# Window attention and a spectral mixture in one launch: small steps moved to other stages and engines

## The chip, the cores and the metric

The kernel runs on one core of a Trainium2 chip. The metric is the device time of one launch in microseconds (us), as the median of several runs.

## What is computed

The input x has 8 images of 128 channels by 56 x 56 pixels (3136 tokens each). Two residual layers follow one another (cut to what matters):

```python
# layer 1: attention over 7x7 windows of 8x8 pixels; each window attends to the 4 best windows
xn = (x - mean_c(x)) / sqrt(var_c(x) + 1e-6)
q, k, v = split(windows(xn) @ W_qkv + b_qkv)
r_idx = top_k(q.mean(window) * SCALE @ k.mean(window).T, 4)
o = softmax(q * SCALE @ k[r_idx].T) @ v[r_idx]             # 8 heads of 16
x = x + (o + depthwise3x3(v)) @ W_o + b_o
# layer 2: 16 spectral filters, by transforms of padded length, mixed over four prefixes of the tokens
t = layernorm(tokens(x))
for i, frac in enumerate((1, 2, 4, 8)):
    outs[i] = pad(conv_by_fft(t[:T // frac], phi) @ (sigma ** 0.25 * M_phi[i]) + short_conv(t, M_u[i]))
y = softmax(log_weights + gumbel)
w = one_hot(argmax(y)) - y + y
out = tokens(x) + sum_i(outs[i] * w[i])
```

## The kernel before

The kernel is written engine by engine, with semaphores set by hand; the order of the code on each engine is the order of its queue. SP's queue issues the DMAs. Five stages follow each other.

**Attention and forward transform** (`attention_and_dft`, L151 to L742), once for each image, all engines one after another in the same pattern. A part of it is the *row loop* (L461 to L481): for each of 7 rows of windows, TensorE forms q (L466), k (L467), v (L476) and then the value tokens, `vtok`, as four matmuls whose weights are pairs of windows of `xn` (L479). ScalarE evicts q twice (L601) and v once into `vpad` (L604). VectorE evicts k (L692) and adds the bias row `bvrow` to the value tokens (L707, four instructions a row). Then the *window loop* (49 windows): scores (L412), maxima (L661), exponentials (L578), transposes (L424, L587), values (L440). It starts when the last value tokens are written (`vt_done`). The projection, the second norm, transposes of tokens (L510) and the *forward transform* (L521, 16 matmuls evicted by VectorE at L734 and ScalarE at L622 in turn) end the image; its last step writes the spectra to DRAM.

**Preparation** (`filter_and_product`, first block, L835 to L1009). It starts behind a barrier of all engines. SP loads 4 tables of filters, 14 small tables, and then the matrices in eight parts `m` of 16 *units* (`mat`, `matu`, two buffers, so that part m waits for the units of part m-2; the code calls 8 x 8 = 64 matrix units with 8 units for each part). TensorE first transforms the filters to `lags` (L887). SP stores these to DRAM in another layout (L860), **waits for the store** (L861), and loads them back as `lagt` (L862); matrices of part 2 and later stand behind this wait on SP's queue. GpSimd repeats `lagt` six times into `lagr` (L874, L876). VectorE and ScalarE work out the mixture weights (`soft`, `col`, `prefix`, L925 to L986) and scale the selectors `sel` and `selu`, for which the first unit waits. A unit is four matmuls into one bank (L905, L906), and is split into three bf16 levels by ScalarE and VectorE in turn: `hi` (L940, ScalarE), `rest` (L993, VectorE), `mid` (L946, ScalarE), and the last write (L1009, VectorE). 14 lag units (L918) are laid between the last 35 matrix units. `psb` has 8 banks, so TensorE is up to 8 units ahead.

**Product loop** (second block, L1051 to L1354): 50 chunks of two frequencies. Its first act is SP's load of the first spectra, `xin` and `join` (L1056, L1057), for which the first matmuls wait (L1129); filters are generated (L1149) and multiplied (L1157), and products are stored to DRAM.

**Inverse transform** (`inverse_and_store`, L1357 to L1455). SP loads the products of image 0 (16 DMAs into `yin`, L1386), the table `idft` (L1397), the products and tokens of images 1 and 2, and then for each later image b: the products of b, the store of image b-3, a wait for that store, the tokens of b. TensorE waits for `idft` and for all 16 pieces of an image, then does 8 groups of 8 matmuls (L1435). VectorE folds (L1447, L1448) and adds the result to the tokens (L1454, four pieces), and the image is stored in one DMA (L1393).

Of the kernel before, what the change touches and what calls it, by code (L numbers as in the profile page):

```python
# [17 lines left out]
F32 = mybir.dt.float32  # L18
# [132 lines left out]
def attention_and_dft(nc, x_d, wqkv_d, bqkv_d, lepe_w_d, lepe_b_d, wo_d, bo_d, cst, x2_d, spec_d, route_d):  # L151

    with ExitStack() as ctx:
# [29 lines left out]
        bvrow = sb("bvrow", [C, C])  # L183
        lw = sb("lw", [C, 9])
        ident = sb("ident", [C, C])
        centre_mat = sb("centre_mat", [C, C])
# [30 lines left out]
        passed, v_copied = sem("passed"), sem("v_copied")  # L217
# [34 lines left out]
        with nc.Block() as block:  # L252
            @block.sync
            def _(sp):
                for s in (x2_stored, route_stored, *u_stored):
                    sp.sem_inc(s, 16 * FREE)
                def load_image(b):
# [11 lines left out]
                    (bvrow[:], bqkv_d[2 * C:3 * C].partition_broadcast(C)),  # L269
# [7 lines left out]
                assert len(loads) == 16  # L277
# [42 lines left out]
            def _(pool):  # L320
# [4 lines left out]
                pool.wait_ge(consts_loaded, 16 * 16)  # L325
# [51 lines left out]
            def _(pe):  # L377
                pe.wait_ge(consts_loaded, 16 * 16)
                pe.wait_ge(ready0, 10)

                def norm_step(b, which, k):
# [15 lines left out]
                    if k >= 2:  # L397
# [6 lines left out]
                        last.then_inc(spread_ready, 1)  # L404

# [47 lines left out]
                def whole_image(b, final):  # L453
# [6 lines left out]
                    for k in range(NW):  # L460
# [12 lines left out]
                        if k >= 2:  # L473
                            pe.wait_ge(v_done, 7 * b + k - 1)
                            pe.wait_ge(vt_done, 28 * b + 4 * k - 4)
                        nc.tensor.matmul(ps[:, p + 4, 0:ROW], wqkv[:, 2 * C:], by_image(xk), start=True, stop=True).then_inc(vv_ready, 1)  # L476
                        for i in range(0, NW, 2):
                            win = xk[:, i * WT:min(i + 2, NW) * WT]
                            last = nc.tensor.matmul(ps[0:win.shape[1], p + 5, i // 2 * C:(i // 2 + 1) * C], win, wqkv[:, 2 * C:],  # L479
                                                    start=True, stop=True)  # L480
                        last.then_inc(vv_ready, 1)  # L481
# [54 lines left out]
            def _(act):  # L536
                act.wait_ge(consts_loaded, 16 * 16)
# [52 lines left out]
                def whole_image(b, final):  # L590
# [4 lines left out]
                    for k in range(NW):  # L595
# [7 lines left out]
                        act.wait_ge(vv_ready, 14 * b + 2 * k + 1)  # L603
                        nc.scalar.activation(vpad[:, 1 + k * WS:1 + (k + 1) * WS, 1:1 + HW],  # L604
                                             ps[:, 4 + 2 * (k % 2), 0:ROW].rearrange("p (r c) -> p r c", r=WS), ACT.Identity,
# [27 lines left out]
            def _(dve):  # L633
# [3 lines left out]
                dve.wait_ge(consts_loaded, 16 * 16)  # L637
# [50 lines left out]

                def whole_image(b, final):
                    for k in range(NW):  # L690
# [12 lines left out]
                        dve.wait_ge(vv_ready, 14 * b + 2 * k + 2)  # L703
                        for odd in range(2):
                            n, half = (NW + 1 - odd) // 2, slice(odd * WT, (odd + 1) * WT)
                            for eo in range(2):
                                nc.vector.tensor_tensor(heads_of(vtok[:, k * NW + odd:k * NW + odd + 2 * n - 1:2, eo, :], eo),  # L707
                                                        heads_of(ps[half, 5 + 2 * (k % 2), 0:n * C].rearrange("p (w c) -> p w c", w=n), eo),
                                                        heads_of(bvrow[half, :].unsqueeze(1).to_broadcast([WT, n, C]), eo), ALU.add).then_inc(vt_done, 1)
# [19 lines left out]
                    for q in range(NGROUP):  # L729
# [5 lines left out]
                        if not final and LAG <= q < LAG + NW + 2:  # L735
                            norm_step(b + 1, 0, q - LAG)
# [757 lines left out]
```

## Time and profile before

| | us |
| --- | --- |
| median of 3 runs | 3322.06 (3320.74 to 3326.9) |
| the profiled execution | 3321.8 |
| its span, first to last instruction | 3320.0 |
| TensorE busy | 3075.7 (93%) |
| VectorE busy | 2258.7 (68%) |
| ScalarE busy | 1978.3 (60%) |
| GpSimd busy | 862.2 (26%) |
| mean granted TensorE clock | 0.966 of full |

By the times of the instructions the stages lie at: attention and forward transforms 0 to 1920, preparation 1921 to 2070, product loop 2070 to 3105, inverse transform 3105 to 3320. A row of the timeline gives start, duration, engine and line, and in brackets the time that the engine sat idle before it and what ended that.

### The profile page before, as it was taken

How to read it: one execution, taken by the hardware profiler on the slowest of the kernel's cores; microseconds unless marked ns; L12 is line 12 of the kernel's file. 1: busy time of each engine (PE TensorE's matmuls, PEld its weight loads, DVE VectorE, ACT ScalarE, POOL GpSimd, SP SyncE). 2: the span in 40 equal slices, each digit the busy share in tenths (PEclk: the TensorE clock that was granted, in tenths of full speed). 3: DMA queues.
4: the chain of work that ended last, by engine and by line, in shares of the span. 5: the costliest groups of instructions: out<-in, count | busy, mean ns of one | idle time of the engine just before them, and what ended most of it. 6: DMA issues, size and time to landing. Idle time of an engine off the chain costs nothing. (4 is left out here: it accounts for less than half of the span.)

```text
span 3320.0 us, 150314 instructions
## 1 busy us (share of the span) xinstructions
PE 3075.7 (93%) x63836; PEld 2357.6 (71%) x63836; DVE 2258.7 (68%) x4158; ACT 1978.3 (60%) x4218; POOL 862.2 (26%) x2722
## 2 busy tenths in 40 slices
PE   6999999989989989989999957999999999999798
PEld 3765756756747747747657613888888888888697
DVE  4876867867867858768768668666666666666344
ACT  4866866856857848748758646555555555555210
POOL 2632623513504506405316210111111111111000
PEclk9999999999999999999999977999999999999899
DMA  1221221221221222122122172233333333332697
GB/s 36 49 68 57 48 69 55 49 71 50 49 85 38 47 79 47 39 84 49 50 73 49 54 129 51 76 86 86 86 86 86 86 88 91 86 93 80 160 255 237
DMA packets 209763, 261.51 MB, mean 79 GB/s; under 512 B 28585, under 2 KB 187637, under 8 KB 200635
## 3 DMA queue, kind: packets, MB, share of 16 engines
q1 hardware_dynamic: 209083, 251.77, 27.8%
q8 instruction: 509, 8.34, 1.1%
q14 instruction: 171, 1.40, 0.2%
HBM read 122.23 MB, written 78.08 MB: 60 GB/s over the span
## 5 line engine op out<-in xcount | busy, mean ns | idle before, releaser
L1317 DVE COPY gf<-psb 128x512 f32<-128x512 f32 x800 | 515.7, 686 | 322.7 <-PE psb L1149 313.9
L578 ACT ACTIVATE shared<-ps,nmax 128x256 f32<-128x256 f32 x1568 | 614.4, 474 | 183.6 <-DVE nmax L661 183.6
L1256 ACT ACTIVATE gf<-psb 128x512 f32<-128x512 f32 x800 | 435.1, 595 | 442.1 <-PE psb L1149 441.8
L661 DVE TENSOR_REDUCE nmax<-ps 128x2 f32<-128x512 f32 x784 | 505.1, 685 | 167.9 <-PE ps L412 167.3
L335 POOL COPY ksel<-kT 128x64 f32 x1568 | 316.2, 243 | 658.5 <-DVE kT L692 629.7
L1149 PEld LDWEIGHTS psb<-vcur,ms 114*128 114x128 bf16 x12800 | 401.1, 98 | 77.8 <-issue 75.9
L1149 PE MATMUL psb<-vcur,ms 114*128 114x64 bf16 x12800 | 444.9, 193 | 7.8 <-issue 7.6
L424 PE MATMUL ps<-ident,shared 128*128 128x128 f32 x3136 | 438.5, 284 | 6.2 <-ACT probT L587 5.3
L424 PEld LDWEIGHTS ps<-ident,shared 128*128 128x128 f32 x3136 | 343.8, 143 | 140.5 <-issue 133.3
L347 POOL COPY vsel<-vtok 64x256 f32 x784 | 324.7, 439 | 429.9 <-PE ps L440 425.5
L587 ACT ACTIVATE probT<-ps 128x512 f32<-128x512 f32 x784 | 431.2, 618 | 3.2 <-PE ps L424 3.2
L1157 PE MATMUL psb<-gf,ux 128*32 128x128 f32 x12672 | 431.5, 276 | 1.2 <-issue 1.1
L412 PE MATMUL ps<-ksel,shared 32*128 32x256 f32 x3136 | 369.3, 435 | 24.6 <-DVE vtok L707 12.4
L1157 PEld LDWEIGHTS psb<-gf,ux 128*32 128x32 f32 x12672 | 323.5, 109 | 26.2 <-issue 2.3
L674 DVE SCALAR_TENSOR_TENSOR xn<-vpad,lw,xn 128x448 f32<-128x448 f32 x448 | 283.5, 633 | 4.0
L440 PE MATMUL ps<-probT,vsel 128*32 128x64 f32 x12544 | 261.0, 222 | 1.3 <-issue 0.6
L440 PE MATMUL ps<-probT,spar 128*32 128x64 f32 x12544 | 254.2, 219 | 4.8 <-issue 3.9
L412 PEld LDWEIGHTS ps<-ksel,shared 32*128 32x128 f32 x3136 | 201.9, 186 | 71.6 <-issue 30.9
L1104 POOL COPY ux<-ux 128x512 f32<-128x512 f32 x50 | 30.7, 613 | 821.6 <-DVE ux L1301 821.6
L440 PEld LDWEIGHTS ps<-probT,vsel 128*32 128x32 f32 x12544 | 195.7, 109 | 67.6 <-issue 66.9
L678 DVE RECIPROCAL rinv<-ps 128x64 f32<-128x64 f32 x392 | 215.0, 549 | 15.8 <-PE ps L440 15.5
L440 PEld LDWEIGHTS ps<-probT,spar 128*32 128x32 f32 x12544 | 209.1, 110 | 7.2 <-issue 6.9
(131 smaller groups left out, 3662.2 us busy)
## 6 DMA issues: line engine op xcount, KB each, us to landing
vsel<-vtok SPq DMA_DIRECT2D x784, 64.0 KB, 1.9
spectrum_scratch<-shared SPq DMA_DIRECT2D x32, 792.0 KB
product_scratch<-zst SPq DMA_DIRECT2D x99, 256.0 KB, 3.3
xin<-spectrum_scratch SPq DMA_DIRECT2D x49, 512.0 KB, 5.4
mix<-const_part_join_dram SPq DMA_DIRECT2D x49, 512.0 KB, 5.0
yin<-product_scratch SPq DMA_DIRECT2D x48, 384.0 KB
xs<-in_x_dram SPq DMA_DIRECT2D x8, 1568.0 KB, 6.7
x_scratch<-xs SPq DMA_DIRECT2D x8, 1568.0 KB, 5.3
```

What stands on the lines that cost most here:

```text
L335: last = nc.gpsimd.tensor_copy(ksel[:, u, j * WT:(j + 1) * WT], kT[:, bass.ds(n * WT, WT)])
L347: last = nc.gpsimd.tensor_copy(vsel[0:WT, u, j // 2].rearrange("p e c -> p (e c)"), vtok[:, bass.ds(routed[j], 1)].rearrange("p a e c -> p ...
L412: nc.tensor.matmul(ps[:, hp, 0:TOPK * WT], qz[rows, w].rearrange("p s t -> p (s t)"), ksel[rows, w % NBUF, :], start=True, stop=True).then ...
L424: last = nc.tensor.transpose(ps[:, 4 + a, (2 * h + kt) * C:(2 * h + kt + 1) * C], prob[:, w % 2, 2 * a + h, kt * C:(kt + 1) * C], ident[:])
L440: last = nc.tensor.matmul(ps[rows, 6 + w % 2, total * WT:(total + 1) * WT], spar[:, eo, :] if total else vsel[:, u, kt, eo, rows], probT[: ...
L578: nc.scalar.activation(prob[:, w % 2, hp, :], ps[:, hp, 0:TOPK * WT], ACT.Exp, bias=nmax[:, w % 2, hp:hp + 1]).then_inc(exp_done, 1)
L587: nc.scalar.activation(probT[:, w % 2, 2 * a:2 * a + 2].rearrange("p a b c -> p (a b c)"), ps[:, 4 + a, :], ACT.Copy).then_inc(t_evac1 if ...
L661: nc.vector.tensor_reduce(nmax[:, w % 2, 2 * a:2 * a + 2], ps[:, 2 * a:2 * a + 2, 0:TOPK * WT], AX.X, ALU.max, negate=True).then_inc(max_d ...
L1149: last = nc.tensor.matmul(ps[:, 2 + blk % 4, 64 * e:64 * e + 64], ms[:, odd, 8 * blk + e, :], vcur[:, z, odd, :], start=True, stop=True)
L1157: last = nc.tensor.matmul(ps[32 * g:32 * g + 32, 6 + f, i * C:(i + 1) * C], turned(z, f, jl, 2 * odd + c), gf[:, odd, f * 2 * JL + 2 * jl ...
L1256: nc.scalar.activation(dst, src, ACT.Copy).then_inc(g_evac1, 1)
L1317: nc.vector.tensor_copy(dst, src).then_inc(g_evac0, 1)
```

## The change

Seven edits are made together:

1. Value tokens are transposes: ScalarE evicts v a second time, with its bias, to `vwin`; TensorE transposes that (`tokens`), one row later than before; VectorE copies the result instead of adding a bias row (`spread_tokens`). v is formed in window order, and `vpad` is written through a rearranged view. `bvrow` and its load go.
2. The mixture weights are worked out in the last image's forward transform: 13 small loads at the kernel's start, three small ScalarE instructions ahead of its evictions, 24 small VectorE instructions after its even evictions.
3. In the preparation SP loads part 0 of the matrices first, then `part` and the filters, then part 1. `matu` is cleared in two halves.
4. The filter transform moves behind the first four units on TensorE, VectorE and ScalarE.
5. `lagr` is written by ScalarE in 7 groups, each ahead of a matrix unit (23, 28, ... 53), instead of by GpSimd in two instructions.
6. The first two loads of spectra are issued at the end of the preparation's SP queue; `idft` is loaded at the start of the product loop.
7. The inverse transform of image 0 goes tile by tile, each with a semaphore of its own, and the last image is stored in four pieces as they are ready.

```diff
-                (bvrow[:], bqkv_d[2 * C:3 * C].partition_broadcast(C)),
+                small = [(lg[:, 0, :], logw_d.partition_broadcast(C)), ...]     # 13 loads, weights_loaded
...
+                def tokens(b, k):
+                    if k >= 2:
+                        pe.wait_ge(vt_done, 28 * b + 4 * k - 4)
+                    pe.wait_ge(vwin_done, 7 * b + k + 1)
+                    for i in range(0, NW, 2):
+                        win = vwin[:, k % 2, i * WT:min(i + 2, NW) * WT]
+                        last = nc.tensor.transpose(ps[0:win.shape[1], 5 + 2 * (k % 2), i // 2 * C:(i // 2 + 1) * C], win, ident[:])
+                    last.then_inc(vt_ready, 1)
...
-                        nc.tensor.matmul(ps[:, p + 4, 0:ROW], wqkv[:, 2 * C:], by_image(xk), start=True, stop=True).then_inc(vv_ready, 1)
-                        for i in range(0, NW, 2):
-                            win = xk[:, i * WT:min(i + 2, NW) * WT]
-                            last = nc.tensor.matmul(..., win, wqkv[:, 2 * C:], start=True, stop=True)
-                        last.then_inc(vv_ready, 1)
+                        nc.tensor.matmul(ps[:, p + 4, 0:ROW], wqkv[:, 2 * C:], xk, start=True, stop=True).then_inc(vv_ready, 1)
+                        if k >= 1:
+                            tokens(b, k - 1)
+                    tokens(b, NW - 1)
...
+                        nc.scalar.activation(vwin[:, k % 2, :], ps[:, 4 + 2 * (k % 2), 0:ROW], ACT.Identity, bias=bv[:]).then_inc(vwin_done, 1)
+                    if final:
+                        act.wait_ge(weights_loaded, 16 * 13)
+                        nc.scalar.activation(col[:, 0:1], sig[:], ACT.Sqrt).then_inc(ssig, 1)
+                        act.wait_ge(ssig, 1)
+                        nc.scalar.activation(col[:, 1:2], col[:, 0:1], ACT.Sqrt).then_inc(ssig, 1)
+                        act.wait_ge(smx, 1)
+                        nc.scalar.activation(soft[:, 1, :], soft[:, 0, :], ACT.Exp, bias=col[:, 2:3], accum_out=col[:, 3:4]).then_inc(sma, 1)
...
                             nc.vector.tensor_copy(ustage[:, s % 2, q % 4, :], ps[0:NFA, q % 2, :]).then_inc(u_evac0, 1)
+                            if final:
+                                mixture_weights(q // 2)
...
-                    for dst, src in filters:
-                        sp.dma_start(dst, src).then_inc(filters_loaded, 16)
...
+                        sp.dma_start(mat[0:64, m % 2, :], mp_d[:, cols]).then_inc(mat_loaded[m % 2], 16)
+                        sp.dma_start(mat[64:128, m % 2, :], mm_d[:, cols]).then_inc(mat_loaded[m % 2], 16)
+                        if m < 2:
+                            sp.wait_ge(matu_zeroed, m + 1)
+                        sp.dma_start(matu[0:12, m % 2, :], mu_d[:, cols]).then_inc(mat_loaded[m % 2], 16)
+                        if m == 0:
+                            sp.dma_start(part[:], cst["part"]).then_inc(loaded, 16)
+                            for dst, src in filters:
+                                sp.dma_start(dst, src).then_inc(filters_loaded, 16)
                         if m == 1:
                             sp.wait_ge(lag_staged0, 2)
                             sp.wait_ge(lag_staged1, 2)
                             ...                                                # lag store, wait, lagt load: as before
+                    load_spectra(sp, 0, 0)
+                    load_spectra(sp, 1, 1)
...
+                        if u == 4:
+                            pe.wait_ge(filters_loaded, 16 * 4)
+                            pe.wait_ge(phi_ready, 2)
+                            ...                                                # the four lag matmuls (L887)
+                            pe.wait_ge(lag_staged0, 2)
+                            pe.wait_ge(lag_staged1, 2)
...
+                            k = order[u][1] - (FROM - 6)
+                            if is_matrix(u) and k >= 0 and k % EVERY == 0 and k // EVERY < NG:
+                                if k == 0:
+                                    act.wait_ge(lag_loaded, 16)
+                                replicate(k // EVERY)
...
-                for lo, hi in ((0, 96), (96, GT * NQ)):
-                    sp.dma_start(idft[lo:hi]...).then_inc(idft_in, 16)
-                for b in range(NIMG - NZ, NIMG):
+                for b in range(NIMG - NZ, NIMG - 1):
                     store(b)
+                b = NIMG - 1
+                for lo, hi, i in REACH:
+                    sp.wait_ge(x3_done, 4 * b + 4 - i)
+                    sp.dma_start(out_d[b, :, lo:hi], x2[:, b % NZ, lo:hi]).then_inc(stored[b % NZ], 16)
...
+                for anti in range(2):
+                    for i, (odd, im, g0, g1) in enumerate(tiles_of(anti)):
+                        pe.wait_ge(tile_in[anti][i], 32)
+                        for r in range(RI):
+                            last = part(0, r, anti, i, (g1 - g0) * NQ)
```

## Rows read from the trace of the kernel before

**Rows 1.** Timeline of TensorE: value tokens of a row, and a window's transposes.
```profile
1705.26 1.19 PE L479 MATMUL ps<-wqkv,xn 128*128 128x128 f32 x8
1706.39 1.02 PE L466 MATMUL ps<-xn,wqkv 128*128 128x448 f32 x2
...
1738.14 1.09 PE L424 MATMUL ps<-ident,shared 128*128 128x128 f32 x8
1739.16 0.65 PE L440 MATMUL ps<-probT,vsel 128*32 128x64 f32 x32
```

**Rows 2.** Timeline at the end of the row loop, VectorE and TensorE.
```profile
1720.42 1.41 DVE L707 TENSOR_TENSOR vtok<-ps,bvrow 64x256 f32<-64x256 f32 x4 [1.09 <-PE ps L479]
1721.94 0.71 PE L412 MATMUL ps<-ksel,shared 32*128 32x256 f32 x8 [1.55 <-DVE vtok L707]
```

**Rows 3.** TensorE by microsecond among transposes (L510): busy, clock, DMA.
```profile
1896.00:1897.00 1.00, 1.00 (x8) 0.58 0.00 0
1897.00:1898.00 1.00, 1.00 (x12) 1.00 0.00 0
```

**Rows 4.** Timeline: an eviction of the last forward transform by VectorE.
```profile
1904.67 0.69 DVE L734 COPY shared<-ps 99x512 f32<-99x512 f32 x1 [1.19 <-PE ps L521]
```

**Rows 5.** Timeline of the preparation: the chain through its stall.
```profile
1929.87 4.35 PE L887 MATMUL psb<-phix,dftb 98*99 98x304 f32 x8 [14.58 <-POOL phix L872]
...
1934.75 0.31 SPq L860 DMA_DIRECT2D lag_scratch<-lags  x1
...
1960.94 0.46 SPq L862 DMA_DIRECT2D lagt<-lag_scratch  x1
...
1965.58 8.27 POOL L874 COPY lagr<-lagt 64x9504 f32<-64x9504 f32 x1 [35.85 <-DMA lagt<-lag_scratch]
...
1965.92 8.47 DVE L1009 SCALAR_TENSOR_TENSOR ms<-mid,part,rest 114x512 bf16<-114x512 bf16 x1
...
1972.02 1.07 PE L905 MATMUL psb<-mat,selm 128*32 128x512 f32 x3 [15.14 <-DMA matu<-in_L_ffn_M_u_dram]
...
1974.01 0.60 ACT L940 ACTIVATE hi<-psb 114x512 bf16<-114x512 f32 x1 [7.34 <-PE psb L906]
...
1976.61 0.75 DVE L993 SCALAR_TENSOR_TENSOR rest<-hi,part,psb 114x512 f32<-114x512 bf16 x1
```

**Rows 6.** Preparation: stretch, length, each engine, clock, DMA share, GB/s.
```profile
1921.00:1941.00 20.00, 4.35 (x8) 2.15 (x8) 5.00 (x27) 2.93 (x7) 4.33 (x4) 0.50 0.86 175
1941.00:1961.00 20.00, 15.54 (x128) 4.00 (x128) 15.42 (x24) 13.14 (x24) 0.00 (x0) 0.91 0.99 28
```

**Rows 7.** Timeline of a unit in the steady rhythm, and a short one.
```profile
1952.96 0.58 ACT L940 ACTIVATE hi<-psb 114x512 bf16<-114x512 f32 x1
1953.93 0.63 ACT L946 ACTIVATE mid<-rest 114x512 bf16<-114x512 f32 x1 [0.40 <-DVE rest L993]
...
1954.66 0.75 DVE L993 SCALAR_TENSOR_TENSOR rest<-hi,part,psb 114x512 f32<-114x512 bf16 x1
...
2067.79 0.28 ACT L946 ACTIVATE mid<-rest 114x96 bf16<-114x96 f32 x1 [0.31 <-DVE rest L993]
```

**Rows 8.** Timeline of the start of the product loop.
```profile
2069.78 0.40 SPq L1056 DMA_DIRECT2D xin<-spectrum_scratch  x1
...
2075.76 3.78 PE L1129 MATMUL psb<-join,xin 128*128 128x128 f32 x16 [17.23 <-DMA join<-const_join_dram]
```

**Rows 9.** Timeline of TensorE and VectorE in the inverse transform.
```profile
3125.49 109.32 PE L1435 MATMUL psc<-idft,yin 100*128 100x197 f32 x640 [23.91 <-DMA idft<-const_idft_dram]
...
3260.65 23.40 PE L1435 MATMUL psc<-idft,yin 100*128 100x197 f32 x128 [3.45 <-DMA yin<-product_scratch]
3285.82 23.40 PE L1435 MATMUL psc<-idft,yin 100*128 100x197 f32 x128 [1.76 <-DMA yin<-product_scratch]
...
3310.52 3.87 DVE L1454 SCALAR_TENSOR_TENSOR x<-y,prefix,x 128x392 f32<-128x392 f32 x4
```

**Rows 10.** Busy time in the inverse transform's first part, same columns.
```profile
3105.00:3188.00 83.00, 62.51 (x362) 62.51 (x363) 26.55 (x52) 7.39 (x22) 0.00 (x0) 0.86 0.96 242
```

More of the change, by code:

```diff
@@ L182, in attention_and_dft @@
         qscale = sb("qscale", [C, 2])
-        bvrow = sb("bvrow", [C, C])
+        vwin = sb("vwin", [C, 2, ROW])
         lw = sb("lw", [C, 9])
         ident = sb("ident", [C, C])
+        lg = sb("lg", [C, 2, 4])
+        soft = sb("soft", [C, 8, 4])
+        col = sb("col", [C, 8])
+        sig = sb("sig", [C, 1])
+        own = sb("own", [C, 8])
         centre_mat = sb("centre_mat", [C, C])
@@ L276, in _ @@
                     sp.dma_start(dst, src).then_inc(consts_loaded, 16)
-                assert len(loads) == 16
+                assert len(loads) == 15
+                small = [(lg[:, 0, :], logw_d.partition_broadcast(C)), (lg[:, 1, :], gumbel_d.partition_broadcast(C)),
+                         (own[:], cst["own_variant"]), (sel[:].rearrange("p a b -> p (a b)"), cst["sel"]), (selu[:], cst["sel_u"])]
+                small += [(sig[16 * i:16 * i + 16, :], sigma_d.unsqueeze(1)) for i in range(8)]
+                assert len(small) == 13
+                for dst, src in small:
+                    sp.dma_start(dst, src).then_inc(weights_loaded, 16)
                 def gather_values(b, w):
@@ new lines, in spread_tokens @@
+                def spread_tokens(b, k):
+                    dve.wait_ge(vt_ready, 7 * b + k + 1)
+                    for odd in range(2):
+                        n, half = (NW + 1 - odd) // 2, slice(odd * WT, (odd + 1) * WT)
+                        for eo in range(2):
+                            nc.vector.tensor_copy(heads_of(vtok[:, k * NW + odd:k * NW + odd + 2 * n - 1:2, eo, :], eo),
+                                                  heads_of(ps[half, 5 + 2 * (k % 2), 0:n * C].rearrange("p (w c) -> p w c", w=n), eo)).then_inc(vt_done, 1)
@@ L702, in whole_image @@
                             nc.vector.max_index(topi[:], top[:], logit[:]).then_inc(topk_step, 1)
[L703 to L709, printed above, removed]
+                        if k >= 1:
+                            spread_tokens(b, k - 1)
+                    spread_tokens(b, NW - 1)
                     dve.wait_ge(v_done, 7 * b + 7)
@@ L1063, in store @@
                         sp.dma_start(prod_d[row:row + NQ].rearrange("q p e -> p q e"), zst[:, f * NQ:(f + 1) * NQ]).then_inc(z_stored[f], 16)
-                load(0, 0)
-                load(1, 1)
                 load_mix(0)
                 load_mix(1)
+                for lo, hi in ((0, 96), (96, GT * NQ)):
+                    sp.dma_start(idft[lo:hi].rearrange("p a i n -> p (a i n)"), cst["idft"][lo:hi]).then_inc(idft_in, 16)
                 sp.wait_ge(xc_ready, 2)
-                load(2, 0)
+                load_spectra(sp, 2, 0)
                 for p in range(0, NCH // 2 - 2):
@@ L1074, in _ @@
                         sp.wait_ge(xc_ready, 2 * ch + 2)
-                        load(ch + 2, (z + 1) % 2)
+                        load_spectra(sp, ch + 2, (z + 1) % 2)
                         store(ch - 1)
@@ L1079, in _ @@
                 sp.wait_ge(xc_ready, 2 * ch + 2)
-                load(ch + 2, 1, LAST)
+                load_spectra(sp, ch + 2, 1, LAST)
                 store(ch - 1)
@@ L1364, in sem @@
             return ctx.enter_context(nc.semaphore(name))
-        idft = sb("idft", [GT * NQ, 2, 4, NH])
         yin = sb("yin", [GT * NQ, NZ, 2, 4, RI * C])
```

223 lines of the change are left out of this document (104 added, 119 removed).

## The prediction

> **What bounds the kernel now.** I read the views in this order: the page's 40 slices (TensorE at 9 tenths nearly throughout, with a dip where the preparation lies), the waits of TensorE (which of its pauses are long), the timeline around each of those pauses, and busy time by stretch for the share of the DMA engines. The reader should see three kinds of time. In the row loop, the window loop and the product loop TensorE is busy without a gap and only its own instructions count. In the preparation it is mostly the pair ScalarE and VectorE that counts, and a long wait on SP's queue. In the inverse transform the DMA engines are busy for 0.96 of the first 83 us, at 242 GB/s, while TensorE still works [rows 10]. The working is made against the profiled execution: 3321.8 us, of which 3320.0 is the span; the median of the runs is 0.3 us above it.
>
> **Edit 1, value tokens as transposes.** Four product matmuls take 1.13 us from their start to that of the next instruction; four transposes of the same widths in the window loop take 1.02 us [rows 1]. So a row costs TensorE between 0 and 0.11 us less; I take 0.11, since the shape is the same, 0.8 us for seven rows. ScalarE gets one more eviction a row; its three took 2.0 us of a row of 3.5, so a fourth of some 0.6 us is covered by TensorE. VectorE copies instead of adding, same shapes and source: nothing. The tail of the loop changes: now the last tokens are formed right after the last v, and VectorE needs 1.41 us for their four evictions, after which the first scores start at once [rows 2]. After the change two token groups follow the last v. The first is ready about 1.0 us before the second; VectorE takes 1.41 us for it, so the last group's eviction starts 0.4 us later than TensorE's end would allow. The second group also needs `vwin` of the last row, which is ready some 0.3 us before TensorE gets to it. Net 0.8 - 0.5 = 0.3 us earlier for each image, 8 images: **-2.1 us**. Ends: no gain from the transposes, +0.5 x 8 = +4; a full 0.2 us a row (the weight loads alone), -9.
>
> **Edit 2, mixture weights.** In the first 20 us of the preparation VectorE's 27 instructions take 5.0 us, some 0.19 us each [rows 6]; 24 of them move. In the last forward transform VectorE idles 1.19 us ahead of an eviction [rows 4], and no step has more than six small instructions (1.15 us), so they fit. On ScalarE the exponential waits for VectorE's first step and holds back the first odd eviction, for which TensorE's fourth matmul waits: about 0.7 us once. **+0.7 us**, between 0 and 2. What it frees is the first unit, which waited for the selectors until 1941; what becomes of that is next. The 13 loads at the kernel's start stand on SP's queue before nothing that is due.
>
> **Edits 3 and 4, order of the preparation.** This is the largest step, and I give it almost nothing. Before, units 0 to 15 ran from 1941 on, and unit 16 had to wait for part 2 of the matrices: TensorE had idled 15.14 us for that DMA when it started at 1972.02 [rows 5]. That load stands on SP's queue behind the wait for the lag store, issued at 1934.75 and done at 1960.94 [rows 5]. So the chain that sets the stage is: filters, lag transform, store, lag load and part 2, unit 16. Units 0 to 15 lie beside it, and starting them 12 us earlier gives only more waiting at unit 16.
> What does the chain do? Call the stage's start 0 (1920.9). Before, the store was issued at 13.9. Now the filters (1.06 MB) follow 1.1 MB of matrices: 2.2 MB at the 175 GB/s of the first 20 us [rows 6], 12.4 us, and some 1 us more by the start-up of a DMA, 13.3. GpSimd's reordering 1.0, the transform 4.35 us at the low clock [rows 5], the last copy 0.5: issued at 19.1, 5.2 us later. But before, 2.2 MB of matrices were issued just ahead of the store, and the engines had 3.5 MB to move by 1941 (175 GB/s over 20 us) [rows 6]; only then does the rate fall to 28 GB/s with the engines at 0.99, which is the store in pieces of 76 bytes. So of the store's 26.2 us about 19.8 are its own. Now nothing is queued ahead of it at 19.1 + 2: it ends at 40.9, against 40.0 before. The rest of the chain, 11.1 us to unit 16, is the same. **+0.9 us.** Ends: the filters 3 us earlier, -3; or the store takes its whole 26.2 us from its issue, +5.3.
>
> **Edit 5, lags by ScalarE.** GpSimd's 8.27 us copy ran beside a VectorE instruction that took 8.47 us instead of 0.75 [rows 5]: VectorE stood still. Yet most of that was under the wait for unit 16, whose `hi` started at 1974.01; its `rest` could have started at 1974.6 and started at 1976.61 [rows 5]. **-2.0 us** and not -8.
> The ScalarE copies: 0.63 us for 512 elements, 0.28 for 96 [rows 7], so 0.84 ns an element and 0.2 fixed. A group is 16 x 96 = 1536 and 16 x 18 = 288 elements: 1.44 + 0.38 = 1.8 us of the queue. ScalarE leads: `hi` ends at 1953.54 and its `rest` starts at 1954.66 [rows 7], a lead of 1.1 us. It can't lead more, since `mid` waits for `rest`. So of each 1.8 us VectorE, which sets the rhythm, loses 0.7; six groups, and the short seventh nothing: **+4.4 us**. The spare 0.40 us a unit [rows 7] can't be saved up. Ends: 0 (if the queue absorbs it) and +15 (twice the time an element).
>
> **Edit 6, spectra early.** SP issued the first spectra at 2069.78 and the first matmuls of the loop started at 2075.76, released by that DMA [rows 8]. With the data there they start some 0.1 us behind the barrier: **-5.9 us**. The low clock follows the restart as before. `idft` at the loop's start is 0.63 MB in front of loads that are due 20 us later: nothing.
>
> **Edit 7, the inverse transform.** TensorE idled 23.91 us until `idft` had landed, at 3125.49 [rows 9]. By tiles it can start near 3109, and image 0 would be done 14 us earlier. But the images come at the pace of the DMA engines. From image 3 on SP's cycle is products, store, wait for the store, tokens: 6.3 MB an image, and TensorE starts image 7 25.17 us after image 6, waiting for its products both times [rows 9]; an image's matmuls take 21.8 us at full clock. With the engines at 0.96 from the start [rows 10], the products of image 4 come when the bytes ahead of them have passed, whatever TensorE does, and TensorE's lead is waited away by then. What stays are the bytes of `idft` that no longer pass here: 0.63 MB at 250 GB/s, **-2.5 us**. Ends: 0, and -14 if TensorE's lead held.
> The last image is now stored in four pieces. After VectorE's last instruction (3314.4) [rows 9] 5.6 us remain of the span, the store of 1.6 MB. The last piece is half of it, and the others start while VectorE still works (its four instructions take 3.87 us): I take a quarter off, **-1.4 us**, between 0 and -2.5.
>
> **Sum.** -2.1 + 0.7 + 0.9 - 2.0 + 4.4 - 5.9 - 2.5 - 1.4 = -7.9 us: 3313.9 in terms of the profiled execution, 3314.2 of the median. I say **3314**.
>
> **Rivals.**
> (a) *The inverse transform is not bound by the DMA engines*: TensorE's lead of 14 us holds to the end. For it: TensorE is busy in all but some 12 us after its start; against: the waits for products in the last images and the share of 0.96. Then -11.5 us more: 3302.5. Chance 0.10.
> (b) *The store takes its 26 us from its issue*, whatever is queued ahead, so the later lag transform is paid in full: +4.4 on the forecast, 3318.5. For it: its length is set by small pieces; against: the rates before and after 1941. Chance 0.13.
> (c) *ScalarE needs twice the time an element* for the broadcast copy (runs of 16 and of 3). Six groups lose 2.5 us instead of 0.7: +11, so 3325, **slower than before**. The change turns from gain to loss where a group takes over 3.1 us. Against: GpSimd did the same pattern at 0.87 ns an element [rows 5]. Chance 0.06.
> (d) *Transposes do not hold TensorE's clock up.* After the last v two groups of transposes and a pause of 2 us follow; if the clock falls in them, the second group and the first scores run at half: 1.0 + 0.7 us an image, 8 images, +14: 3328. Against: among L510's transposes, with nothing else on TensorE, the clock rose from 0.50 to 1.00 [rows 3]. Chance 0.04. The Trainium skill, "TensorE: Matmul & The Clock Gate", section "Part 4: PE-mode transpose", says that transposes do not count as busy for the clock; by that rule this rival would be the outcome, and this trace speaks against it.
> (e) *The early spectra do not help*, since the block's barrier or something else holds the first join: 3320. Chance 0.05.
> The forecast, with every mechanism as told and sizes that may be off by some 4 us in sum, has 0.62.
>
> **Range and chances.** The forecast alone spans 3308 to 3320. Taking in (b) above and most of the way to (a) and (c): 3302 to 3323. About 0.2% of this time, 6.6 us, is what a measurement of this kernel can tell from no change. Faster than 3315.4: 0.62 x 0.65 + (a) 0.10 + a little of (b) = 0.53. Slower than 3328.6: half of (d) and the far end of (c), 0.05. The rest, 0.42, is within.
>
> **What would show it.** In the profile after: TensorE waits at unit 16 again, longer than 15 us (more like 25), released by part 2's DMA; the lag store is issued near 19 us into the preparation and takes 21 to 22 us, not 26 (if 26, rival b). No VectorE instruction of 8 us there, but seven pairs of ScalarE copies of 1.4 and 0.4 us, each followed by a wait of VectorE of 0.7 us (rival c: 2.8 and 0.6). The loop's first join follows the barrier at once. In the inverse transform TensorE starts some 16 us earlier, but waits for products from image 1 or 3 on, and its last image starts only 2.5 us earlier relative to the stage's start (rival a: no such waits). Per image the first scores come 0.3 us earlier after the row loop's start; the clock at the tokens stays 1.00 (rival d). The forecast is wrong in its main step if unit 16 starts much before 50 us into the preparation.

## The result, and the profile after

| | before | after |
| --- | --- | --- |
| median, us | 3321.4 (3316.61 to 3326.9, 4 runs) | 3281.36 (3280.11 to 3287.41, 4 runs) |
| ratio, 95% interval | | 0.9884, 0.9869 to 0.99 |
| span of the profiled execution, us | 3320.0 | 3278.4 |
| forecast | | 3314, range 3302 to 3323 |

The changed kernel is faster by 40 us by the medians (38 by the ratio) where 8 were forecast; the time lies far below the range. The table cuts both spans at the same places: the first load of the preparation on SP's queue, the first join matmul of the product loop, the first load of products. It gives, for each edit's place, what the prediction had.

| stretch | before | after | difference | forecast |
| --- | --- | --- | --- | --- |
| row loop, 8 images (L458 to the first scores) | 217.6 | 183.1 | -34.5 | -2.1 |
| window loop, 8 images | 1200.9 | 1207.9 | +7.0 | 0 |
| rest of the attention stage, last transform in it | | | -2.7 | +0.7 |
| preparation, to the first join | 154.9 | 153.5 | -1.4 | -2.6 |
| product loop | 1029.2 | 1027.2 | -2.0 | 0 |
| inverse transform | 215.1 | 207.0 | -8.1 | -3.9 |

(Forecast of the preparation: +0.9 - 2.0 + 4.4 - 5.9. The rest of the attention stage takes 499.5 to 509.7 us in the fourteen profiled executions of all the kernels here, so its -2.7 is no more than scatter.) Nearly the whole surprise is in the row loop. First the page's busy time, in which TensorE has 37.1 us less than before, then TensorE's timeline through a row and the end of the row loop (start, duration, engine, line, operands, records, and the idle time before it with what ended that):

```profile
PE 3038.6 (93%) x63612; PEld 2326.7 (71%) x63612; DVE 2250.3 (69%) x4158; ACT 2018.6 (62%) x4288; POOL 853.7 (26%) x2721
```

```profile
1438.01 0.92 PE L495 MATMUL ps<-xn,wqkv 128*128 128x448 f32 x2
1438.76 0.60 PE L423 MATMUL ps<-ident,vwin 128*128 128x128 f32 x4
1439.20 0.92 PE L486 MATMUL ps<-xn,wqkv 128*128 128x448 f32 x2
...
1453.21 0.63 PE L423 MATMUL ps<-ident,vwin 128*128 128x128 f32 x4 [0.38 <-ACT vwin L623]
1455.83 0.71 PE L432 MATMUL ps<-ksel,shared 32*128 32x256 f32 x8 [1.99 <-DVE vtok L763]
```

From the start of the four transposes to the next instruction 0.44 us pass, against 1.13 before [rows 1]. The q matmul behind them (L486) runs to the next in 0.75 us instead of 0.86, so a row takes 2.69 us instead of 3.48, and seven rows about 5.4 us less. The end gives some of it back: the wait for `vtok` ahead of the first scores is 1.99 us against 1.55 [rows 2], as the prediction said it would be; a wait of 0.38 for `vwin` is new; and another 0.3 us is that no instruction follows right behind the last two groups, so that their whole duration (0.60 and 0.63 us) shows. The row loop of an image measures 22.52 us against 26.84.

In the preparation (timeline of all engines, the chain through its stall):

```profile
1905.80 0.63 POOL L945 COPY phix<-phi 98x512 f32<-98x512 f32 x1 [11.49 <-DMA lagw<-const_lag_join_dram]
1907.25 4.34 PE L957 MATMUL psb<-phix,dftb 98*99 98x304 f32 x8 [2.08 <-POOL phix L946]
1912.12 0.31 SPq L931 DMA_DIRECT2D lag_scratch<-lags  x1
1933.24 0.46 SPq L933 DMA_DIRECT2D lagt<-lag_scratch  x1
1944.23 1.08 PE L972 MATMUL psb<-mat,selm 128*32 128x512 f32 x3 [18.95 <-DMA matu<-in_L_ffn_M_u_dram]
...
1955.94 1.52 ACT L992 ACTIVATE lagr<-lagt 64x1536 f32<-64x1536 f32 x1
1957.36 0.43 ACT L994 ACTIVATE lagr<-lagt 64x288 f32<-64x288 f32 x1
1958.31 0.75 DVE L1035 SCALAR_TENSOR_TENSOR rest<-hi,part,psb 114x512 f32<-114x512 bf16 x1 [0.76 <-ACT hi L1012]
...
2044.18 2.04 PE L1163 MATMUL psb<-join,xin 128*128 128x128 f32 x8 [11.30 <-PEq L907]
```

The stage starts at 1890.66. The store of the lags is issued 21.5 us into it (13.9 before [rows 5]) and takes 21.1 us (26.2 before). TensorE again waits at unit 16, for part 2's DMA. Six groups of copies are each followed by a VectorE wait of 0.76 us. The first join follows the barrier without waiting for a DMA; before, it stood 5.98 us behind SP's load [rows 8].

Timeline of the inverse transform (TensorE, VectorE, SP), and below it busy time by stretch (stretch, length, PE, weight loads, DVE, ACT, POOL, clock, DMA share, GB/s):

```profile
3075.83 24.32 PE L1464 MATMUL psc<-idft,yin 100*128 100x197 f32 x128 [8.50 <-DMA yin<-product_scratch]
3104.16 66.86 PE L1464 MATMUL psc<-idft,yin 100*128 100x197 f32 x384 [4.01 <-DMA yin<-product_scratch]
3172.73 23.40 PE L1464 MATMUL psc<-idft,yin 100*128 100x197 f32 x128 [1.70 <-DMA yin<-product_scratch]
3198.63 21.73 PE L1464 MATMUL psc<-idft,yin 100*128 100x197 f32 x128 [2.50 <-DMA yin<-product_scratch]
3223.51 23.40 PE L1464 MATMUL psc<-idft,yin 100*128 100x197 f32 x128 [3.15 <-DMA yin<-product_scratch]
3247.81 21.73 PE L1464 MATMUL psc<-idft,yin 100*128 100x197 f32 x128 [0.90 <-DMA yin<-product_scratch]
...
3270.85 3.87 DVE L1498 SCALAR_TENSOR_TENSOR x<-y,prefix,x 128x392 f32<-128x392 f32 x4
3271.51 3.58 SPq L1446 DMA_DIRECT2D out_dram<-x  x4
```

```profile
3082.00:3165.00 83.00, 78.99 (x459) 78.68 (x458) 35.15 (x70) 9.78 (x29) 0.00 (x0) 0.96 0.97 252
```

TensorE starts 4.4 us into the stage instead of 20.6 and then waits for products five more times, down to the last image. The DMA engines are as full as before, 0.97 against 0.96 [rows 10]. This window begins 10.6 us into its stage and that of [rows 10] at its start; at the same place (10.6 to 93.6 us) the kernel before has 0.95 and 247 GB/s, and over the first 83 us the changed kernel has 0.96 and 245, so the 252 is no sign of a higher rate. The last image starts 176.4 us into the stage, against 180.9 [rows 9].

### The profile page after: what moved, and what is told of

Its sections match the earlier page's. It is cut to its first block and busy times, and to the rows that moved or that the text cites. A ratio compares the mean times of both kernels' runs of the same rounds, so it can differ in the third digit from the quotient of the medians.

```text
span 3278.4 us, 149972 instructions
## 1 busy us (share of the span) xinstructions
PE 3038.6 (93%) x63612; PEld 2326.7 (71%) x63612; DVE 2250.3 (69%) x4158; ACT 2018.6 (62%) x4288; POOL 853.7 (26%) x2721
## 5 line engine op out<-in xcount | busy, mean ns | idle before, releaser
L705 DVE RECIPROCAL rinv<-ps 128x64 f32<-128x64 f32 x392 | 215.1, 549 | 15.3 <-PE ps L460 15.0
```

## The experiments

They ran as three groups, each beside the kernel before on the same chip. A change of a few us lies within the scatter of the times there, so the stage lengths of each profiled execution (us, cut as above) decide:

| kernel | ratio, 95% | row loop, an image | window loop | prep. to join | inverse |
| --- | --- | --- | --- | --- | --- |
| before | 1 | 26.84 | 1200.9 | 154.9 | 215.1 |
| changed | 0.9884 | 22.52 | 1207.9 | 153.5 | 207.0 |
| e1 | 0.9922, 0.9893 to 0.9952 | 22.51 | 1207.8 | 156.2 | 213.1 |
| e2 | 0.9981, 0.9966 to 0.9997 | 26.83 | 1206.7 | 154.8 | 202.9 |
| e3 | 0.9997, 0.9982 to 1.0013 | 27.05 | 1217.3 | 153.9 | 204.5 |
| e4 | 0.9986, 0.997 to 1.0001 | 26.84 | 1206.3 | 156.3 | 206.0 |
| f1 | 0.9874, 0.9851 to 0.9897 | 22.52 | 1199.6 | 152.4 | 205.3 |
| f2 | 0.9882, 0.9859 to 0.9905 | 22.52 | 1200.8 | 153.0 | 208.7 |
| f3 | 0.9868, 0.9846 to 0.989 | 22.52 | 1202.7 | 148.3 | 205.7 |
| f4 | 0.9869, 0.9837 to 0.9901 | 22.52 | 1208.4 | 145.1 | 205.0 |
| g1 | 0.9883, 0.9861 to 0.9905 | 22.52 | 1215.9 | 150.1 | 204.5 |
| g2 | 0.9868, 0.9844 to 0.9891 | 22.52 | 1217.7 | 143.6 | 204.5 |
| g3 | 0.9878, 0.9854 to 0.9901 | 22.52 | 1212.1 | 153.1 | 207.0 |
| g4 (changed again) | 0.9899, 0.988 to 0.9919 | 22.52 | 1210.1 | 153.6 | 205.7 |

No edit touches the window loop, and it takes 1200 to 1218 us, both within the runs whose attention stage has the changed kernel's code (f1 1199.6, g2 1217.7): the +7.0 in the table of the result belongs to the single executions, at least in its main part. The row loop repeats to 0.01 us an image from the second image on (the first one takes 1.7 to 3.2 us more), the preparation to about 1.5 and the inverse transform to about 2.

### Where the 35 us of the row loop come from (e1 to e3)

**e1**: the kernel before with edit 1 alone (`vwin`, `tokens`, `spread_tokens`, the window order of v).

> The kernel before with edit 1 alone (value tokens as transposes). Theory P (four transposes take one pass each, 0.44 us a row in place of 1.13): the row loop is 4.3 us shorter in each image, 8 images, 35 us, and the total is 27 to 36 us below the kernel before (less if the window loop gives some back). Theory of the prediction (transposes cost what products cost): 2 us below. Rival O (the other edits made the attention stage faster, say the loads at its start): no change here.

**e2**: the changed kernel with edit 1 undone.

> The changed kernel with edit 1 undone, all others kept. Theory P: 27 to 36 us above the changed kernel, so 6 to 14 us below the kernel before. Rival O: as fast as the changed kernel. The preparation and the inverse transform should look as in the changed kernel.

**e3**: the changed kernel, its order and waits kept, with a product in the place of the transpose:

```diff
-                        last = nc.tensor.transpose(ps[...], win, ident[:])
+                        last = nc.tensor.matmul(ps[...], win, ident[:], start=True, stop=True)
```

> The changed kernel with the four transposes written as ordinary products with the identity: same operands, same order, same waits, same evictions; only the transpose mode is off. Theory P (passes): eight matmul records a row instead of four, some 0.5 to 0.7 us more a row, 56 rows, 28 to 39 us above the changed kernel. Rival Q (the gain comes from the order: tokens a row later, v in window order, bias by ScalarE): no more than 3 us above it.

Measured: 3296.77 us for e1, 3315.06 for e2 and 3324.84 for e3, the kernel before at 3325.0 beside them. Edit 1 alone brings 28 us by the medians, and the change without it 10. By stages e1 has the whole gain in the row loop (22.51 us an image), and e2 none. e3 settles which part of edit 1 brings it. Its timeline of TensorE in a row:

```profile
1477.92 1.19 PE L423 MATMUL ps<-ident,vwin 128*128 128x128 f32 x8
1479.04 1.02 PE L486 MATMUL ps<-xn,wqkv 128*128 128x448 f32 x2
```

The same four operations on the same data leave 8 records and take 1.12 us, as the products before did, and the row loop takes 27.05 us, 0.2 more than before. So the new order of the row loop, the fourth ScalarE eviction and the copy in place of the addition bring nothing; the gain is the transpose itself. The groups of TensorE's instructions by line say the same by their counts. Before, L424 and L479:

```profile
L424 PE MATMUL ps<-ident,shared 128*128 128x128 f32 x3136 | 438.5, 284 | 6.2 <-ACT probT L587 5.3 <-issue 0.7
L479 PE MATMUL ps<-wqkv,xn 128*128 128x128 f32 x448 | 66.8, 280 | 0.0
```

and after, L423:

```profile
L423 PE MATMUL ps<-ident,vwin 128*128 128x128 f32 x224 | 33.8, 274 | 3.0 <-ACT vwin L623 3.0
```

4 products x 7 rows x 8 images are 224, and L479 has 448 records: two for each f32 product. L424 stands in a loop over `h` and `kt` (two values each), called twice a window: 8 transposes x 49 windows x 8 images are 3136, one record each. After the change the 224 transposes leave 224 records.

### What the inverse transform gains, and from what (e4, f1, f2)

**e4**: the kernel before with edit 7 and the early load of `idft` alone.

> The kernel before with edit 7 and the early load of idft alone. In the changed kernel the inverse transform took 207.0 us in place of 215.1. Theory: 8 us below the kernel before (4.5 from the start of the last image, 1.7 from its clock, 1.9 from the last store). By the prediction's terms 3.9 below.

**f1**: the changed kernel; image 0 waits for all its tiles before its first matmul:

```diff
-                        pe.wait_ge(tile_in[anti][i], 32)
+                        if anti == 0 and i == 0:
+                            for an2 in range(2):
+                                for i2 in range(4):
+                                    pe.wait_ge(tile_in[an2][i2], 32)
```

> The changed kernel, but TensorE waits for all pieces of image 0 before its first matmul of the inverse transform. Theory D (the stage is set by the DMA engines): TensorE starts some 13 us later and the total moves by no more than 1.5 us. Rival (a) of the prediction (TensorE's lead holds): some 10 us above the changed kernel.

**f2**: the changed kernel, the last image in one store:

```diff
-                for b in range(NIMG - NZ, NIMG - 1):
+                for b in range(NIMG - NZ, NIMG):
                     store(b)
-                b = NIMG - 1
-                for lo, hi, i in REACH:
-                    sp.wait_ge(x3_done, 4 * b + 4 - i)
-                    sp.dma_start(out_d[b, :, lo:hi], x2[:, b % NZ, lo:hi]).then_inc(stored[b % NZ], 16)
```

> The changed kernel with the last image stored in one DMA. Theory: from the end of VectorE's last instruction to the end 5.6 us again in place of 3.7, so 1.9 us above the changed kernel; by the prediction's term 1.4.

Measured: e4 3320.39 us beside 3325.0; f1 3269.9 and f2 3276.0 beside 3312.18. The old form of the stage takes 215.1 and 213.1 us (before, e1); the new one, in ten executions without f1 and f2, 202.9 to 207.0, mean 205.3. That is 8.8 us less. f1's TensorE starts 13 us later than the others, and this is its timeline:

```profile
3081.33 153.73 PE L1464 MATMUL psc<-idft,yin 100*128 100x197 f32 x896 [21.37 <-DMA yin<-product_scratch]
3236.99 23.40 PE L1464 MATMUL psc<-idft,yin 100*128 100x197 f32 x128 [1.93 <-DMA yin<-product_scratch]
```

Seven images run without a wait, the eighth starts 173.0 us into the stage, no later than elsewhere, and the stage takes 205.3 us. The early start by tiles is worth nothing that shows: TensorE's lead is waited away, as the prediction held against its rival (a).

The 8.8 us lie in four places.

- *Up to SP's first load of tokens behind the wait for a store*, the stage takes 83.5 and 82.4 us in the old form and 77.2 to 82.6, on average 79.0, in the new: 3.9 less. Up to there the DMA engines move 20.1 MB in the old form and 19.5 in the new, which lacks `idft`. At the old rate (240 and 244 GB/s) that is 2.5 us. The other 1.4 are a rate of 236 to 252 GB/s, which scatters around the old one.
- *From there to the start of the last image* it is 1.3 us less, which is within the scatter of the start (172.3 to 176.4 us in the new form).
- *The last image* runs in 21.6 to 21.7 us in all ten new executions (granted clock 1.00, 2.4 GHz), and in 23.40 in before and e1 (0.93, so a part of it at 1.2 GHz): 1.7 less. The edits do not ensure it: f1 and f2 have 23.40 too, and so has the last image but one of the changed kernel (3223.51). What decides between the two is open.
- *The four pieces*: from VectorE's last end to the end of the span 5.6 us pass in the three executions with one store (before, e1, f2) and 3.7 to 3.8 with four, 1.9 less.

So 2.5 and 1.9 us are tied to the edits; the other 4.4 are not shown to be theirs. The medians can't tell: e4's interval reaches from nothing to 10 us.

### The preparation (f3, f4, g1 to g4)

**f3**: the changed kernel with `lagr` written by GpSimd in two instructions, as before.

> The changed kernel with lagr written by GpSimd in two instructions again. Theory of the prediction: six waits of 0.75 us on VectorE go (4.5 us), and some 2 us come back since GpSimd's 10.4 us run beside VectorE when the stall at unit 16 ends: 2 to 3 us below the changed kernel. Rival L (the whole of GpSimd's time falls on VectorE): 4 to 6 us above it.

**f4**: the changed kernel, part 2 of the matrices ahead of the wait for the store of the lags:

```diff
                         if m == 1:
...
+                        if m == 2:
                             sp.wait_ge(lag_stored, 16)
                             sp.dma_start(lagt[...], lag_d...).then_inc(lag_loaded, 16)
```

> The changed kernel, but SP issues part 2 of the matrices right after the lag store, before it waits for that store (the reload of the lags comes behind part 2). Theory C (unit 16 waits for the queue behind the store's wait): unit 16 starts some 5 us earlier in the preparation, and the total is 4 to 6 us below the changed kernel. Rival (the DMA engines are as busy either way): within 1 us of it.

Measured: f3 3268.67 us, f4 3273.16, beside 3312.18. f3's preparation takes 148.3 us and not 153.5. GpSimd and VectorE there:

```profile
1934.32 8.29 POOL L948 COPY lagr<-lagt 64x9504 f32<-64x9504 f32 x1 [29.21 <-DMA lagt<-lag_scratch]
```

```profile
1942.85 0.75 DVE L1029 SCALAR_TENSOR_TENSOR rest<-hi,part,psb 114x512 f32<-114x512 bf16 x1 [12.75 <-ACT hi L1006]
1943.51 1.29 DVE L1045 SCALAR_TENSOR_TENSOR ms<-mid,part,rest 114x512 bf16<-114x512 bf16 x1
```

The copy ends at 1942.61, and VectorE has nothing to do before 1942.85, since unit 16 has not come. Only the small second copy costs some 0.5 us. From unit 16's `rest` to the first join f3 takes 93.8 us, the changed kernel 97.3 (the other 1.7 us of the 5.2 are a unit 16 that came earlier): ScalarE's copies cost about what was forecast, but there was next to nothing left to save by them. e1 and e4, with the old preparation, have unit 16 late too (TensorE starts it 54.7 and 54.8 us into the stage) and show no VectorE instruction over 1.07 us; the 2.0 us of the one profiled execution before [rows 5] belonged to a unit 16 that TensorE started 3.6 us earlier, at 51.1.

f4 gets unit 16 earlier: TensorE starts it 45.2 us into the stage instead of 53.6, although SP needs 10.72 us to issue the load. SP and TensorE:

```profile
1923.76 10.72 SPq L919 DMA_DIRECT2D mat<-in_L_ffn_M_phi_plus_dram  x1
```

```profile
1946.38 1.07 PE L973 MATMUL psb<-mat,selm 128*32 128x512 f32 x3 [15.81 <-DMA matu<-in_L_ffn_M_u_dram]
```

The preparation takes 145.1 us, the shorter wait passed on in full. That shows the last link of the chain on which edits 3 and 4 were costed: unit 16 waits for a load that stands behind the wait for the store.

**g1**: the changed kernel, each group of `lagr` in three ScalarE instructions at three units in a row. **g2**: g1 and f4 together. **g3**: f3 and f4 together. **g4**: the changed kernel again.

```diff
-                            if is_matrix(u) and k >= 0 and k % EVERY == 0 and k // EVERY < NG:
+                            if is_matrix(u) and k >= 0 and k % EVERY < 3 and k // EVERY < NG:
-                                replicate(k // EVERY)
+                                replicate(k // EVERY, k % EVERY)
```

> The changed kernel, with the copy of the lags cut smaller: each group of five frequencies is copied by three ScalarE instructions ahead of three consecutive matrix units (768, 768 or 576, and 288 elements) in place of two ahead of one unit (1536 and 288). In the profile after, each of the six full groups takes 1.5 + 0.4 us of ScalarE at once and is followed by a wait of VectorE of 0.76 us, while ScalarE waits 0.40 us a unit for VectorE in the steady rhythm. Theory H (the loss is a matter of the size of one piece: ScalarE leads by 1.1 us and a unit gives back 0.40): the waits of 0.76 us vanish and the preparation, from the first load of a matrix to the first join, takes 149.0 us in place of 153.5. Rival (the spare time of ScalarE is a dead time that no other instruction can use, so that every us of copying is paid): it stays at 153.5 or grows by the fixed cost of seven more instructions, 1.4 us, to 154.9.

> The changed kernel with the smaller copies of the run before and, besides, part 2 of the matrices issued on SP's queue ahead of the wait for the lag store instead of behind it. With part 2 ahead alone the preparation took 145.1 us. Theory I (the two waits, of TensorE for part 2 and of VectorE behind the copies, lie one after the other on the path): the gains add, and it takes 140.6 us, 8.4 + 4.5 below 153.5. Rival (the cover of the one is the other: with unit 16 earlier, lagt or its copies are late for the first lag unit): the preparation stays at 143 to 145 us, and TensorE shows a wait for ScalarE's lagr.

> The changed kernel with lagr written by GpSimd in two instructions, as in the kernel before, and part 2 of the matrices issued ahead of the wait for the lag store. With GpSimd alone, in the changed order, its 8.29 us copy ran inside TensorE's wait for part 2 and the preparation took 148.3 us, 5 less than the changed kernel's. Theory J (the collision with VectorE is only hidden by that wait): with unit 16 at 45 us, the copy runs from 45 to 53.5 us into the stage, a VectorE instruction of 5 to 8 us shows, and the preparation takes 146 us, above the 140.6 of the run before. Rival (VectorE is not held at all, the 8.47 us of the kernel before had another cause): no long VectorE instruction, and 140.6 us.

> The changed kernel itself, on the same chip as the three runs before, to set them against it. All theories: the ratio to the kernel before is near 0.988; row loop 22.52 us an image; preparation 152.4 to 154.8 us as in the five runs that share its code; inverse transform 203 to 207 us. The window loop, whose code no edit touches, took 1200.9 to 1208.4 us for eight images over these runs; if it is a matter of the single execution it lies in that range again.

Measured, beside 3324.71: g1 3285.66 (6 runs), g2 3283.4 (5), g3 3284.42 (5), g4 3289.92 (6). In g1 ScalarE goes like this:

```profile
1969.12 0.63 ACT L1022 ACTIVATE mid<-rest 114x512 bf16<-114x512 f32 x1 [0.40 <-DVE rest L1039]
1969.66 0.85 ACT L995 ACTIVATE lagr<-lagt 64x768 f32<-64x768 f32 x1
1970.42 0.57 ACT L1016 ACTIVATE hi<-psb 114x512 bf16<-114x512 f32 x1
```

VectorE has no wait behind any group, and from unit 16's `rest` to the first join 93.4 us pass instead of 97.3: the loss was the size of a piece. The whole preparation is 150.1 us, with unit 16's `rest` at 56.7 us into the stage. g2 has the same 93.4 us behind a `rest` at 50.2 and takes 143.6 us, not 140.6. No wait for `lagr` shows; 2.4 of the 3 us are that unit 16 came later than in f4 (TensorE starts it at 47.6 us, against 45.2; SP's issue took 12.32 us). g3 shows the collision again:

```profile
1951.05 8.35 POOL L949 COPY lagr<-lagt 64x9504 f32<-64x9504 f32 x1 [35.46 <-DMA lagt<-lag_scratch]
```

```profile
1951.62 0.75 DVE L1030 SCALAR_TENSOR_TENSOR rest<-hi,part,psb 114x512 f32<-114x512 bf16 x1 [10.82 <-ACT hi L1007]
1952.28 7.66 DVE L1046 SCALAR_TENSOR_TENSOR ms<-mid,part,rest 114x512 bf16<-114x512 bf16 x1
1960.05 0.75 DVE L1030 SCALAR_TENSOR_TENSOR rest<-hi,part,psb 114x512 f32<-114x512 bf16 x1
```

From unit 16's `rest` to the join it takes 100.7 us, 7.3 more than g2, and the preparation 153.1, more than the 146 expected: with the cover gone, GpSimd's copy costs almost its full length, and unit 16's `rest` came at 52.4 besides. So edit 5 as it was made gains 3.4 us where unit 16 comes early (g3 against f4, 100.7 and 97.3) and loses 3.5 where it comes late, as it does in the changed kernel (f3 against it, 93.8 and 97.3). In the profiled execution of the kernel before the collision cost 2.0 us, less than the copies, and in e1 and e4 next to nothing.

g4 gives 3285.7 to 3291.62 us in six runs, g2 3273.18 to 3284.03 in five: g2 is the faster of the two, by 6.5 us of the medians (10 by the preparations). f3 and g2 have the lowest ratios, 0.9868 both, but the intervals of the changed kernel and of all the f and g runs overlap, so the ratios alone rank nothing.

## Why the prediction was wrong

**Edit 1: the step that failed.** "four transposes of the same widths in the window loop take 1.02 us [rows 1]", hence 0 to 0.11 us a row. The row says x8, and so does the product's row beside it, but they don't count the same thing. Its 1.02 us are for eight transposes, 0.13 us each; four products are eight records and 1.13 us. With the right count the same row gives 0.51 us for four transposes, 0.62 us less a row, 4.3 for seven; less the 0.5 for the end that is 3.8 an image, 31 for eight. Measured: 4.32 an image, 34.5 in all. What the corrected sum leaves out partly cancels: the transposes take 0.44 us, and the q matmuls of six rows are 0.11 us shorter, while the end costs 1.1 us instead of 0.5. The evidence was in [rows 1]: L466 is one matmul and has x2. The end bound of 0.2 us a row fell with it; it should have been some 0.6, half of the time of the four products.

The wait for the last tokens was sized rightly, +0.44 us where 0.4 was forecast, but in part by luck. It comes from the spacing of the last two token groups, forecast as 1.0 us of transposes and measured as 0.98 (1452.23 to 1453.21): 0.60 of transposes and 0.38 of the new wait for `vwin`. That wait was forecast as covered by 0.3 us, for a TensorE that takes 1.02 us over the group ahead; it takes 0.60.

The clock (rival d) did not fall among the transposes: it is 1.00 (2.4 GHz) in the 2 us around the last group and in the pause behind it. It falls to 0.50 (1.2 GHz) only after TensorE has idled 2 us for `vtok` and issued the first scores, and goes the same way in the kernel before (1.00, 0.69, 0.50 from 1720 to 1726). Busy time of each engine in stretches of 2 us; the clock is the third number from the end:

```profile
1452.00:1454.00 2.00, 1.46 (x10) 0.72 (x7) 1.47 (x5) 1.82 (x4) 0.95 (x6) 1.00 0.00 0
1454.00:1456.00 2.00, 0.17 (x4) 0.20 (x8) 1.67 (x6) 0.90 (x1) 1.38 (x9) 1.00 0.00 0
1456.00:1458.00 2.00, 0.62 (x9) 0.25 (x8) 1.43 (x3) 0.70 (x2) 2.00 (x8) 0.66 0.15 33
1458.00:1460.00 2.00, 2.00 (x8) 1.42 (x8) 1.65 (x3) 0.87 (x3) 1.56 (x6) 0.50 0.38 82
```

The Trainium skill, "Perfetto Trace Analysis", section "Optimizing Tensor Performance", "Transposes", says to use the transpose for a transposition and not a standard matmul, as it skips the arithmetic. e3 against the changed kernel agrees, with 1.12 against 0.44 us for four.

**Edit 2** cost +0.44 us (forecast +0.7): from the first matmul of the last transform to the preparation 21.10 us pass before and in e4, and 21.54 to 21.56 in e2 and the changed kernel. The place was named rightly: ScalarE's exponential, with a table load that the prediction did not name, holds back its first eviction.

```profile
1869.30 1.28 ACT L643 ACT_TABLE_LOAD   x1
1871.19 0.30 ACT L643 ACTIVATE soft<-soft,col 128x4 f32<-128x4 f32 x1 [0.61 <-DVE col L728]
1871.49 0.57 ACT L649 ACTIVATE shared<-ps 99x512 f32<-99x512 f32 x1
```

**Edits 3 and 4** cost or brought nothing that repeats (forecast +0.9). The load of `lagt` is issued 40.1, 43.9 and 44.0 us into the old preparation (before, e1, e4) and 41.4 to 44.3 into the new one in eight executions. The store is issued 5 to 8 us later and takes 20.6 to 24.1 us instead of 26.2 to 30.5. That fits the prediction's account, that part of its time was the matrices queued ahead of it; no run varies that alone. Rival (b) fell: the store does not take 26 us from its issue.

**Edit 5**: the copies cost 0.76 us a group and 3.5 to 3.9 us in all (f3, g1), forecast +4.4. Its other half, -2.0, shrinks to 0.3 to 0.5 us in f3, e1 and e4. It was read from the one execution of the old preparation in which unit 16 came earliest, and the prediction had itself put unit 16 later. Rival (c) fell: 1.52 and 0.43 us for a group.

**Edit 6**: the first join starts 1.40 us after the last VectorE write, where it was 7.34 before (6.8 in e1 and e4): 5.9 us earlier, as forecast, or 5.4. Rival (e) fell.

The preparation in sum: 155.8 us on average in the old form (before, e1, e4), 153.5 in the new (six executions of its code), -2.3; forecast -2.6. That the sum is so near is partly luck: of its four terms +0.9 and -2.0 were not there in the measured size, +4.4 was 0.5 to 0.9 too large, and the errors offset each other.

**Edit 7**: -8.8 against -3.9. The bytes of `idft` are 2.5 us, as forecast, and the store 1.9 (forecast 1.4). The remaining 4.4 us had no term: 1.4 by a rate of the DMA engines that happened to be higher, 1.3 on the way to the last image, 1.7 by the clock in the last image. The runs do not show that they come from the edits. Rival (a) fell, by f1.

With the measured sizes, -34.5 + 0.4 - 2.3 - 8.8 = -45 us. The ratio gives 33 to 44 us. The product loop (1025 to 1031 us, no difference between the forms) doesn't hold the rest, and the window loop scatters by more than it; whether a few us are given back there is open.

## What to carry to other kernels

Before a duration is taken from a grouped row, its count should be divided by the number of operations that the code issues: an f32 product leaves two records and a transpose one, and two rows with the same count are then not the same work. A copy or a load that is moved to save a collision should be priced at the place where it will run after all the other edits: here the collision lay under a wait that the same change made longer. And where one engine leads another by 1.1 us, the size of the pieces decides what added work costs: in one piece of 1.8 us it cost the follower 0.76 us each time, in pieces of 0.85 and 0.44 us at units in a row nothing (g1).

## What the runs showed of the hardware

- Four f32 transposes of 128 x 128 and narrower take TensorE 0.44 us at a granted clock of 1.00 (the changed kernel), the same operations as f32 products with the identity 1.12 us (e3). An f32 product leaves two records in the trace, a transpose one.
- While GpSimd copied `lagt` to `lagr`, both in SBUF, for 8.35 us (g3), VectorE's `rest`, with one operand in SBUF and one in PSUM, ran its usual 0.75 us; the next instruction, `ms<-mid,rest` with both operands in SBUF, was held for 7.66. The Trainium skill, "SBUF — State Buffer", section "Who interferes with whom", says that a VectorE instruction with two SBUF inputs contends with a GpSimd instruction that reads SBUF, and that one with at most one, outside the modes that use both ports, doesn't; this trace agrees in both halves.
- A load issued behind a store in 76-byte pieces took SP's queue 10.4 to 12.3 us to issue (f4, g2, g3), where the same load takes 0.60 with the store done. TensorE still started unit 16 earlier, 45.2 to 49.8 us into the stage instead of 51.9 to 55.1 with the load issued after the store.
